# Rounding weights to fp4 with a magic number made by ScalarE instead of VectorE

## The edit

ScalarE computes 2^22 times the absolute value of the scaled weights and writes it as bf16 (w_m, now double). VectorE takes the maximum with 1.5 times 2^22, adds it to the weight clipped from below at -6 in one operation, subtracts it again, and then clips from above at 6 and multiplies with the scale in one operation. The two passes for the exponent bits and the magic number in f32 and POOL's product with the scale are gone. The inverse scale comes from an integer subtraction on its bits (254 times 2^23 less the scale's bits) instead of a reciprocal.

```diff
--- before.py
+++ after.py
@@ -29,9 +29,11 @@
 EPS = 1e-5
 EXP_BITS = 0x7F800000
 TINY = 2.0 ** -100
+INV_BITS = 254.0 * 2.0 ** 23
 L0_SCALE = float(S) ** -0.5
 L1_SCALE = float(DH) ** -0.5
 BIG = 1.5e38
+GRID = 2.0 ** 22
 
 
 def build(nc, x, ctx_in, mask, g_xattn, g_ffn, w_gate, w_up, w_down, wq, wk, wv, wo,
@@ -293,7 +295,7 @@
                 WQ = INTER
                 w_raw = raw2
                 w_u = alloc(st, "w_u", [P, 2, WQ], F32)
-                w_m = alloc(st, "w_m", [P, WQ], F32)
+                w_m = alloc(st, "w_m", [P, 2, WQ], BF16)
                 w_q = alloc(st, "w_q", [P, 2, WQ], BF16)
                 NB = INTER // BLK
                 w_amax = alloc(st, "w_amax", [P, NB], F32)
@@ -324,7 +326,7 @@
                 s_xT, s_xhi, s_xlo = (sem(n) for n in ("s_xT", "s_xhi", "s_xlo"))
                 s_sim, s_max, s_exp, s_pn, s_av, s_res = (sem(n) for n in ("s_sim", "s_max", "s_exp", "s_pn", "s_av", "s_res"))
                 s_wraw = [sem(f"s_wraw{i}") for i in range(3)]
-                s_wsc, s_wu, s_wr, s_wq, s_wT, s_wTc = (sem(n) for n in ("s_wsc", "s_wu", "s_wr", "s_wq", "s_wT", "s_wTc"))
+                s_wsc, s_wu, s_wabs, s_wq, s_wT, s_wTc = (sem(n) for n in ("s_wsc", "s_wu", "s_wabs", "s_wq", "s_wT", "s_wTc"))
                 blk = st.enter_context(nc.Block())
 
 
@@ -466,10 +468,6 @@
                                 pool.tensor_tensor(k_rot[:, :], k_t1[:, :], k_t2[:, :], ALU.add).then_inc(s_krot, 1)
                             if u == 7:
                                 split_v_lo(1)
-                        if 0 <= w < NT:
-                            pool.wait_ge(s_wr, w + 1)
-                            pool.tensor_tensor(w_view(w_q[:, w % 2, :], w), w_view(w_q[:, w % 2, :], w),
-                                               scale_view(w_s[:, w % 3, :], w), ALU.mult).then_inc(s_wq, 1)
 
                 @blk.scalar
                 def _(act):
@@ -498,6 +496,14 @@
                         act.wait_ge(s_ctT, b + 1)
                         act.activation(xT_hi[:, :, b * P:(b + 1) * P], by_chunk(b_ctx[b % 4][:, :]), ACT.Copy).then_inc(s_cthi, 1)
 
+                    def magnitudes(t):
+
+                        r, n = tile_rows(t), blocks_of(t) * BLK
+                        act.wait_ge(s_wu, t + 1)
+                        need(act, s_wq, t - 1)
+                        act.activation(w_m[0:r, t % 2, 0:n], w_u[0:r, t % 2, 0:n], ACT.Abs, scale=GRID).then_inc(s_wabs, 1)
+
+                    magnitudes(0)
                     for t in range(STEPS):
                         if t < 2:
                             for b in range(4 * t, 4 * t + 4):
@@ -536,6 +542,8 @@
                                                bw[1][:, 0:256].rearrange("p (c i) -> p c i", c=2), ACT.Copy)
                                 act.activation(wdT[0:ILAST, 10, m * P:(m + 1) * P], bw[1][0:ILAST, 256:384],
                                                ACT.Copy).then_inc(s_wTc, 1)
+                        if 0 < t - W0 + 1 < NT:
+                            magnitudes(t - W0 + 1)
                         if t == T_IN:
                             input_norm(act, 0)
                         if u in K_SPLIT_AT:
@@ -603,43 +611,42 @@
                         return mark(dve.tensor_scalar(e, e, TINY, 0.25, ALU.max, ALU.mult))
 
                     def inverse_scale(t, at):
+
                         r, n = tile_rows(t), blocks_of(t)
                         dve.wait_ge(s_dve, at)
-                        dve.reciprocal(w_rs[0:r, t % 3, 0:n], w_s[0:r, t % 3, 0:n]).then_inc(s_wsc, 1)
-
-                    def weights(t):
+                        dve.tensor_scalar(w_rs[0:r, t % 3, 0:n].bitcast(I32), w_s[0:r, t % 3, 0:n].bitcast(I32),
+                                          -1.0, INV_BITS, ALU.mult, ALU.add).then_inc(s_wsc, 1)
+
+                    def grid(t):
 
 
                         r, n = tile_rows(t), blocks_of(t) * BLK
-                        u, m = w_u[0:r, t % 2, 0:n], w_m[0:r, 0:n]
-                        dve.wait_ge(s_wu, t + 1)
-                        need(dve, s_dve, rounded_at[0])
-                        a = mark(dve.tensor_scalar(m.bitcast(I32), u.bitcast(I32), EXP_BITS, None, ALU.bitwise_and))
+                        m = w_m[0:r, t % 2, 0:n]
+                        dve.wait_ge(s_wabs, t + 1)
+                        a = mark(dve.tensor_scalar(m, m, 1.5 * GRID, None, ALU.max))
                         if t + 2 < NT:
                             block_max(t + 2)
+                        return a
+
+                    def onto_grid(t, a):
+                        r, n = tile_rows(t), blocks_of(t) * BLK
+                        u = w_u[0:r, t % 2, 0:n]
                         dve.wait_ge(s_dve, a)
-                        a = mark(dve.tensor_scalar(m, m, 1.0, 1.5 * 2.0 ** 22, ALU.max, ALU.mult))
-                        return a
-
-                    def weights_add(t, a):
+                        return mark(dve.scalar_tensor_tensor(u, u, -6.0, w_m[0:r, t % 2, 0:n], ALU.max, ALU.add))
+
+                    def off_grid(t, a):
                         r, n = tile_rows(t), blocks_of(t) * BLK
-                        u, m = w_u[0:r, t % 2, 0:n], w_m[0:r, 0:n]
-                        dve.wait_ge(s_dve, a)
-                        return mark(dve.tensor_tensor(u, u, m, ALU.add))
-
-                    def weights_sub(t, a):
-                        r, n = tile_rows(t), blocks_of(t) * BLK
-                        u, m = w_u[0:r, t % 2, 0:n], w_m[0:r, 0:n]
                         dve.wait_ge(s_dve, a)
                         need(dve, s_wT, t - 1)
-                        rounded_at[0] = mark(dve.tensor_tensor(w_q[0:r, t % 2, 0:n], u, m, ALU.subtract))
+                        rounded_at[0] = mark(dve.tensor_tensor(w_q[0:r, t % 2, 0:n], w_u[0:r, t % 2, 0:n], w_m[0:r, t % 2, 0:n],
+                                                               ALU.subtract))
                         return rounded_at[0]
 
-                    def weights_clip(t, a):
-                        r, n = tile_rows(t), blocks_of(t) * BLK
-                        u = w_q[0:r, t % 2, 0:n]
+                    def to_weights(t, a):
+                        u = w_view(w_q[:, t % 2, :], t)
                         dve.wait_ge(s_dve, a)
-                        dve.tensor_scalar(u, u, 6.0, -6.0, ALU.min, ALU.max).then_inc(s_wr, 1)
+                        dve.scalar_tensor_tensor(u, u, 6.0, scale_view(w_s[:, t % 3, :], t), ALU.min,
+                                                 ALU.mult).then_inc(s_wq, 1)
 
                     rounded_at = [0]
                     for t in (0, 1):
@@ -657,13 +664,13 @@
                             dve.wait_ge(s_x[t], 16)
                             ln_stats(dve, x_res[:, t, :])
                         if 0 <= w < NT:
-                            a = weights(w)
+                            a = grid(w)
                         if 0 <= b2 < B:
 
                             dve.wait_ge(s_sim, b2 + 1)
                             c = mark(dve.tensor_reduce(sm[:, 0:1], bs[:, 0:P], AX_X, ALU.max))
                         if 0 <= w < NT:
-                            a = weights_add(w, a)
+                            a = onto_grid(w, a)
                         if 0 <= b2 < B:
                             dve.wait_ge(s_dve, c)
                             dve.tensor_scalar(sm[:, 1:2], sm[:, 0:1], -L0_SCALE, None, ALU.mult).then_inc(s_max, 1)
@@ -675,14 +682,14 @@
                             dve.scalar_tensor_tensor(x_res[:, b3, :], bo[:, :], tg[:, 0:1], x_res[:, b3, :],
                                                      ALU.mult, ALU.add).then_inc(s_res, 1)
                         if 0 <= w < NT:
-                            a = weights_sub(w, a)
+                            a = off_grid(w, a)
                         if 0 <= w < NT - 2:
                             e = scale(w + 2, e)
                         if 0 <= b2 < B:
                             dve.wait_ge(s_exp, b2 + 1)
                             c = mark(dve.reciprocal(sm[:, 3:4], sm[:, 2:3]))
                         if 0 <= w < NT:
-                            weights_clip(w, a)
+                            to_weights(w, a)
                         if 0 <= b2 < B:
                             dve.wait_ge(s_dve, c)
                             need(dve, s_av, b2)
```

## What the kernel has to compute

```python
def _quant_elem(x, mbits):                     # weights: mbits = 1, max_norm = 6
    e = jnp.floor(jnp.log2(jnp.maximum(jnp.abs(x), 2.0 ** (-30))))
    e = jnp.maximum(e, 0.0)
    step = jnp.exp2(e - mbits)
    return jnp.clip(jnp.round(x / step) * step, -max_norm, max_norm)

def _mx_quant(x, mbits):                       # blocks of 32 along the last axis
    amax = jnp.max(jnp.abs(xb), axis=-1, keepdims=True)
    scale = jnp.exp2(jnp.floor(jnp.log2(jnp.where(amax > 0, amax, 1.0))) - 2)
    return (_quant_elem(xb / scale, mbits) * scale).reshape(s)

x = x + tanh(g_xattn[0]) * attention0(ctx, ctx, layernorm(x))
x = x + tanh(g_ffn[0]) * mx_ffn(layernorm(x), w_gate, w_up, w_down)   # inter = 1376
x = x + tanh(g_xattn[1]) * attention1(layernorm(x), ctx, ctx, wq, wk, wv, wo)
x = x + tanh(g_ffn[1]) * lora_ffn(layernorm(x))
```

## Baseline

| What | Value |
|---|---|
| time, median of 3 runs (lowest to highest) | 901.09 us (899.82 to 902.49) |
| span of the profiled execution | 898.6 us |
| TensorE busy | 778.9 us (87%) |
| VectorE busy | 635.5 us (71%) |
| ScalarE busy | 426.8 us (47%) |
| POOL busy | 374.8 us (42%) |

### One profiled run, no edit

How to read it: one execution, slowest core, us unless ns; L and a number is a source line. 1 busy time by engine, 2 the same in 40 slices (tenths; PEclk the granted TensorE clock), 3 DMA queues, 4 the chain that set the end, 5 groups by cost and what they waited for, 6 DMA issues and landing times.

```text
span 898.6 us, 12223 instructions
## 1 busy us (share of the span) xinstructions
PE 778.9 (87%) x3816; PEld 594.2 (66%) x3824; DVE 635.5 (71%) x1117; ACT 426.8 (47%) x1068; POOL 374.8 (42%) x313
## 2 busy tenths in 40 slices
PE   2678777665666887899999999999999999999998
PEld 2566655554233456677777778777777777777875
DVE  5999979994689774666666666666666666656655
ACT  2443432224334354655555655655556656555520
POOL 2467757864466563523333333222333332234320
PEclk9798999678899798999999999999999999999999
DMA  8533231212500003310310310401203101000002
GB/s 299 188 117 107 89 109 56 79 47 97 161 1 0 1 1 83 101 41 24 82 49 12 105 35 0 117 23 56 60 23 82 47 12 53 19 1 1 1 1 93
DMA packets 52234, 55.60 MB, mean 62 GB/s; under 512 B 7576, under 2 KB 33304, under 8 KB 52192
## 3 DMA queue, kind: packets, MB, share of 16 engines
q1 hardware_dynamic: 52192, 55.09, 19.6%
HBM read 44.59 MB, written 10.49 MB: 61 GB/s over the span
## 4 chain that ended last, share of the span: by engine, by line
PE 54%; ACT 3%; DVE 2%; POOL 1%; issue 1%; DVEq 0%; ACTq 0%; POOLq 0%
PE c_q L168 6%; PE c_q L166 6%; PE c_q L167 6%; PE c_ot L1488 6%; PE c_o L166 6%; PE c_o L167 6%; PE c_o L168 6%; PE c_s L1475 6%; PE c_pt L1482 3%; ACT pr L1258 1%; POOL wo_lo L1243 1%; DVE nmax L1336 0%; ACT pT L1265 0%; DVE oT_lo L1347 0%; PE c_o L1602 0%
## 5 line engine op out<-in xcount | busy, mean ns | idle before, releaser
L1212 POOL TENSOR_TENSOR pn<-pr,rinv 128x512 f32<-128x512 f32 x64 | 66.7, 1042 | 335.6 <-DVE rinv L1343 335.6
L1258 ACT ACTIVATE pr<-sc_m,nmax 128x128 f32<-128x128 f32 x256 | 99.7, 391 | 111.8 <-DVE nmax L1338 111.8
L166 PE MATMUL c_o<-wo_hi,oT_hi 128*128 128x512 f32 x256 | 107.8, 421 | 3.3 <-DVE oT_lo L1347 3.3
L167 PE MATMUL c_o<-wo_lo,oT_hi 128*128 128x512 f32 x256 | 101.9, 398 | 0.0
L168 PE MATMUL c_o<-wo_hi,oT_lo 128*128 128x512 f32 x256 | 101.9, 398 | 0.0
L166 PE MATMUL c_q<-xT_hi,split 128*128 128x512 f32 x240 | 99.6, 415 | 0.0
L168 PE MATMUL c_q<-xT_hi,split 128*128 128x512 f32 x240 | 94.7, 395 | 0.0
L167 PE MATMUL c_q<-xT_lo,split 128*128 128x512 f32 x240 | 94.1, 392 | 0.0
L1475 PEld LDWEIGHTS c_s<-raw 128*128 128x128 f32 x512 | 67.4, 193 | 31.4 <-issue 31.3
L144 POOL TENSOR_TENSOR r_sin<-r_swap,tab 128x512 f32<-128x512 f32 x64 | 82.4, 1287 | 9.3 <-ACT r_swap L139 8.6
L149 DVE TENSOR_TENSOR r_cos<-c_q,tab 128x512 f32<-128x512 f32 x60 | 41.5, 692 | 63.1 <-ACT r_swap L139 63.1
(11 more groups left out here) (258 smaller groups left out, 1939.5 us busy)
## 6 DMA issues: line engine op xcount, KB each, us to landing
raw<-in_L_xattn_wq_dram SPq DMA_DIRECT2D x32, 256.0 KB, 4.8
wo_raw<-in_L_xattn_wo_dram SPq DMA_DIRECT2D x28, 256.0 KB, 2.6
kt_scratch<-k_rot SPq DMA_DIRECT2D x16, 256.0 KB, 2.0
v_scratch<-v_out SPq DMA_DIRECT2D x16, 256.0 KB, 2.3
raw<-kt_scratch SPq DMA_DIRECT2D x8, 512.0 KB, 3.7
raw<-v_scratch SPq DMA_DIRECT2D x8, 512.0 KB, 5.1
raw<-in_L_ffn_w_down_dram SPq DMA_DIRECT2D x8, 344.0 KB, 3.9
raw<-in_L_ffn_w_gate_dram SPq DMA_DIRECT2D x10, 256.0 KB, 4.4
```

The source lines that it names most:

```text
L166: pe.matmul(out_ap, lhs[0], rhs[0], start=start, stop=False)
L167: pe.matmul(out_ap, lhs[0], rhs[1], start=False, stop=False)
L1212: pool.tensor_tensor(pn[:, :, :], pr[:, :, :], rinv[:, :].unsqueeze(2).broadcast_to([P, R, S]), ALU.mult).then_inc(s_nrm, 1)
L1258: last = act.activation(pr[:, h, :], sc_m[:, h, :], ACT.Exp, bias=nmax[:, 1, h:h + 1], scale=L1_SCALE, accum_out=rsum[:, h:h + 1])
```

## Forecast, written ahead of the run

VectorE was taken to end last, partly waiting on POOL through mutual exclusion. Gains of 17 us in seven later steps and 8 us in eight attention steps took 901 us to 876 us, between 864 and 889.

## On the chip

The edit saved 2.7% of the run time.

The changed kernel took 875.54 us (median of 4 runs, 874.80 to 876.89) against 900.46 us (898.34 to 902.49) for the kernel before on the same chip: ratio 0.9727, 95% interval 0.9709 to 0.9745. The profiled execution spans 873.3 us.

A forecast was written before the change was run, and what follows sets the result against it.

The forecast's parts named there:

- VectorE ends last: While FFN weights are quantised, VectorE is busy 18.70 and 19.93 of 20 us, much of it not work.
- VectorE's own bill: VectorE's work per weight tile hardly moves: two f32 passes leave, a bf16 maximum comes, the clip becomes a fused product.
- The fused product: On VectorE, the clip of 0.5 us becomes a fused product of about 1.2 to 1.4 us.
- the bf16 maximum: On VectorE, a new pass of about 0.5 us, as the bf16 clip took.
- So the gain is the exclusion: VectorE and POOL exclude each other on such operands; removing POOL's second product from 15 tiles gives the gain.
- the eight steps with attention: Weight quantisation beside attention: 1 us gained per step, 8 us in all.
- seven later ones: Later quantisation steps: the whole product counted as gain, about 2.4 us each, 17 us in all.
- TensorE's wait for the softmax: In the attention steps TensorE waits for the softmax mid-row on VectorE, where the longer last product falls; 1 us each counted.
- what follows the stage: The stages behind the weight quantisation move forward unchanged.
- the absolute value ahead of the half swap on ScalarE: Delays the rotation by another microsecond; with both fused operations waiting for POOL, 908 us; slower had 0.05.

## Afterwards

### Why the prediction was right in its time and right only in part in its cause

**The main cause.** The time fell from 900.46 to 875.54 us because POOL's product with the scale left a stage in which VectorE is full. With that product left out and every VectorE instruction kept, the kernel before took 878.50 us, 22.0 less. The rest of the change nearly cancels: doing the product on VectorE with fused clips, with the magic number still made there, took 892.58 us, 14.1 more than leaving it out (in two of six runs near 898.3, 19.8 more); making the magic number on ScalarE as well then gave 17.0 back. These terms are differences along one order of steps. In the other order ScalarE's magic number came first and brought 7.1 us (893.38 with the product still on POOL), and the product's move then 17.8.

**What bounds the stage.** The prediction said that VectorE ends last and is partly not working but waiting inside its instructions. That held. In the first stage VectorE was busy for 193.3 of 221 us before and 166.6 of 198 us after; with POOL's product left out the same 271 instructions took 173.3 us, and idle time stayed (27.7 and 26.7 us). In the changed kernel a 1376-wide fused add that started inside a POOL product of 2.51 us took 3.64 us, its last 1.46 after POOL had ended. The Trainium skill, SBUF — State Buffer, section "Who interferes with whom", has it that the two engines share one pair of SBUF ports as an exclusive lock, held for the whole instruction. By that rule the trace agrees, to about 0.1 us: 2.18 us of waiting and then 1.46, against 1.57 for the add elsewhere.

**VectorE's own bill.** The prediction let it hardly move. In the shortest times that the traces show for 1024 columns, the large passes over a weight tile (five before, four after) sum to 4.2 us a tile before and 4.0 after, so that held. With their waiting they went from 6.18 to 5.37 us. The fused product, put at 1.2 to 1.4 us, took 1.31 on average; the bf16 maximum, put at 0.5, took 0.83 with its waiting and 0.42 at the shortest. But a small net does not make the two parts small: either half of the change alone would have brought 7 to 8 us, 893.38 us with the product back on POOL and ScalarE's magic number kept, 892.58 us the other way round.

**"So the gain is the exclusion."** The prediction put the whole gain on VectorE and POOL shutting each other out over the operands of POOL's product. This step was too narrow. Of the 22.0 us that leaving the product out saved, 20.0 were VectorE's busy time, as it said. But fills in the product's place in the kernel before, which read no operand, took 892.52 us, against 878.50 without product or fills and 899.87 for the kernel before beside them. So the product's operands are not needed for a large loss; occupying POOL is enough. VectorE was busy for 193.3 us before, 181.5 with fills and 173.3 with neither, and idle for 27.7, 33.0 and 26.7 us. The large passes over the weights, summed, lost nothing by the fills (96.8 us, 96.3 with neither, 105.7 before). What came back was the time of the short instructions that work out the scale (18.3 us, 10.6 with neither, 19.3 before), and the idle time on top. The trace has one of these, of 0.17 us undisturbed, take 1.24 us beside POOL's rotation. So the 9.4 us in the large passes went with the product itself, and the rest can return without its operands. The 14.0 us that the fills brought back are no exact share of the product's 22.0, as the fills took 46.1 us on POOL and the product 35.6, and they began without waiting for VectorE. The same section of the Trainium skill says that a VectorE instruction with two SBUF inputs contends with a GpSimd instruction that reads SBUF and not with one that only writes it. The trace agrees: a 1376-wide add took 1.59 us beside the fills.

**The sum by steps.** Predicted were 8 us for the eight steps with attention and 17 us for seven later ones. From VectorE's first pass of the rotation to its ninth, a stretch with eight of the products, it was 102.0 us before and 93.5 after, 8.6 less: right in size, and its reason, TensorE's wait for the softmax, was not tried. From the ninth to the sixteenth, 71.5 and 58.4, 13.0 less. Only six products lie there, 2.2 us each where 2.4 were counted; the remaining one lies ahead of the first pass, where 1.7 us were saved. So 17 was too large by 2.3 us, and what follows the stage moved by 2.0, which the sum had left at nothing. That the total came out within half a microsecond is partly luck. The prediction had named the absolute value ahead of the half swap on ScalarE as a way to lose time. ScalarE did wait there for POOL's inverse-scale product, 25.9 us in five waits, but no run shows that this cost time: with the product left out and no absolute value on ScalarE, the later stretch took 60.2 us, longer than the 58.4 of the changed kernel.

**More work on POOL in the new kernel.** The product's elements added again on an idle buffer cost 28.3 us (903.86) and took 42.7 us on POOL; operand-free fills cost 21.6 us (897.15) and took 35.8. With the fills VectorE's four large passes were no longer than after the change (5.41 against 5.37 us per 1024-wide tile), while the short instructions of the scale took 8.2 us more and VectorE was idle for 11.7 us longer. Here POOL's rotation, its inverse-scale product, ScalarE's absolute value and the half swap behind it form a closed loop, in a late step 8.96 us a turn without fills and 11.32 with them. As VectorE was busy for all of the 8.96 us too, the traces do not tell which of the two sets the pace.

**Not settled.** How the loss by fills divides between lateness and the order in which instructions meet was not tried, with the inverse-scale product or the scale's short instructions moved; nor was it taken apart whether the fills' own writing holds VectorE up. The divisions into busy and idle time are readings of one trace per kernel. TensorE's granted clock rose with the change, from 0.88 to 0.92 of full speed in the first stage; whether that gave some of the time was not tried either.

### What to carry to other kernels

Where VectorE is full, look for its instructions that last longer beside POOL than alone: that time is POOL's work, and taking it away from POOL can be worth more than half of its length (here 22.0 of 35.6 us). If VectorE takes the work over, free some of VectorE's time with it: without that 8.0 us were left, with it 24.9. To tell operands from occupation, put fills in its place, and compare the time that they really took on POOL (here 46.1 us). Sum all of VectorE's instructions by kind before a reason is read from one meeting: a meeting may only have moved, and short instructions between the large passes can hold as much waiting as those. And when a producer on a third engine is put in front of other work in that engine's list, follow the loop that it closes before more is given to any engine on it.

### What the runs showed of the hardware that was not expected

With fills in the product's place in the kernel before, a POOL fill of 512 bf16 columns took 524 ns in the median and up to 1.19 us: four in a row took 2.88 us while VectorE ran an f32 pass with one tensor operand (0.93 us for 1376 columns) and the add. Even very small VectorE instructions stand for POOL: the scale's 128x43 exponent mask took 0.17 us alone and up to 2.49 us in the kernel after. The fused add of two SBUF operands waits as the plain add does (3.64 and 3.78 us at the longest for 1376 columns, 1.57 and 1.59 undisturbed), while the 512-wide fused operation with an operand in PSUM stayed at 738 ns on average in both kernels.
